# Path counts from a byte copy of the rows, and the early units one block later

### Which function is being tuned?

```python
D = _pairwise_euclidean(small, large)          # 1024 x 1024 for each batch
R = _dtw_cost(D)                               # R[i,j] = D[i,j] + min(up, left, diagonal)
i_idx, j_idx, valid = _backtrack(R, T_small, T_large)
contrib = small[i_idx] * valid[:, None].astype(small.dtype)
expanded = jnp.zeros((T_large, d), dtype=small.dtype).at[j_idx].add(contrib)
...
x = x + _L0_xattn_ref(ctx_1024, _layernorm(x, axis=-1))
x = x + _L0_ffn_ref(_layernorm(x, axis=-1), W_r, W_k, W_v, mu_r, mu_k)
```

### What was edited?

The scan writes the row of its own step, and no longer that of the step before. ScalarE copies the high byte of each mark as a whole number, with no sign taken, into a history of two blocks; TensorE reads each copied column twice in a row, and the two sums share a matmul with an added constant. VectorE waits for ScalarE's copy of a block before it writes over it, no longer for TensorE's count. The sums are rounded with two operations of ScalarE in place of three. A unit is expanded one block later than before, ahead of the row bounds in a block that has both; the last early stage has two of its units in its first block. The final phase waits for the accumulated early results batch by batch.

```diff
-INSIDE = 2.0**15
+INSIDE, BESIDE = 120, 36
...
-UNIT_AT = {STAGE_BLOCK[u // B] - u % B: u for u in range(EARLY)}
+UNITS_AT = {}
+for _u in range(EARLY):
+    UNITS_AT.setdefault(STAGE_BLOCK[_u // B] - max(_u % B + 1 - _u // (EARLY - B), 1), []).append(_u)
...
-        both = part(reg_b, 22720, 2 * pitch, "p (q t w) -> p q t w", FP16, q=2, t=RING)
-        left = both[:, 1]
+        ring_bytes = part(reg_b, 22720, pitch, "p (t w z) -> p t w z", U8, t=RING, w=W + 2)[:, :, :, 1]
+        hist = part(reg_b, 22720 + pitch, W * TB, "p (a t w) -> p a t w", FP16, a=2, w=W)
+        beside = part(reg_b, 22720 + pitch + W * TB, TB, "p (t q) -> p t q", FP16, q=2)
...
             # ScalarE, for each block k
-                if k % 2:
-                    act.activation(left[:, at:at + n, 1:W + 1], ring[:, at - 1:at - 1 + n, 1:W + 1], ACT.Sign)\
-                       .then_inc(left_ready, 1)
-                else:
-                    act.activation(left[:, 0:1, 1:W + 1], ring[:, RING - 1:RING, 1:W + 1], ACT.Sign)
-                    act.activation(left[:, 1:n, 1:W + 1], ring[:, 0:n - 1, 1:W + 1], ACT.Sign).then_inc(left_ready, 1)
+                act.activation(hist[:, k % 2, 0:n], ring_bytes[:, at:at + n, 1:W + 1], ACT.Copy).then_inc(hist_ready, 1)
                 act.wait_ge(cnt_in_psum, i + 1)
...
-                if k in UNIT_AT:
-                    u = UNIT_AT[k]
-                    if u % B == 0:
-                        act.wait_ge(path_in_psum, 1 + u // B)
...
+                for u in UNITS_AT.get(k, ()):
                     if u % B < B - 1 and u:
                         act.wait_ge(early_in_psum, JT * u)
                     for m in range(JT):
                         take_early(u, m)
                         if u % B < B - 1 and m < 3 * UC:
                             path_part(u + 1, m // 3, m % 3)
+                if k in STAGE_BLOCK[:-1]:
+                    stage = STAGE_BLOCK.index(k)
+                    act.wait_ge(path_in_psum, 1 + stage)
...
...
             # TensorE, for each block k
-                pe.wait_ge(left_ready, i + 1)
+                pe.wait_ge(hist_ready, i + 1)
...
+                sums = ps[k % 2][:, 0:2 * n].rearrange("p (t q) -> p t q", q=2)
+                pe.matmul(sums, identb[:, :], beside[:, 0:n], start=True, stop=False)
                 for j in range(W):
-                    last = pe.matmul(ps[k % 2][:, 0:2 * n].rearrange("p (q t) -> p q t", q=2), identb[:, :],
-                                     both[:, :, at:at + n, 1 + j], start=(j == 0), stop=(j == W - 1))
+                    last = pe.matmul(sums, identb[:, :], hist[:, k % 2, 0:n, j].unsqueeze(2).broadcast_to([P, n, 2]),
+                                     start=False, stop=(j == W - 1))
                 last.then_inc(cnt_in_psum, 1)
-                pe.wait_ge(cnt_in_psum, i + 1)
-                pe.sem_inc(ring_free, 1)
+                for u in UNITS_AT.get(k, ()):
+                    early_expand(u)
+                if k in UNITS_AT:
+                    busy(22, 5)
                 if k in STAGE_BLOCK:
                     busy(18, 5)
                     row_counts(STAGE_BLOCK.index(k))
                     busy(14, 5)
-                if k in UNIT_AT:
-                    early_expand(UNIT_AT[k])
-                    busy(22, 5)
...
             # VectorE, for each step t of block k
-                if t % TB == 3 and k < NBLK - 1:
-                    dve.wait_ge(ring_free, NBLK - 1 - k)
-                dve.tensor_tensor_scan(ring_out[:, (t - 1) % RING, 1:W + 2], choice[:, t % RING, :],
-                                       ring[:, t % RING, 1:W + 2], ring[:, t % RING, 0:1],
+                if t % TB == TB - 1 and k < NBLK - 2:
+                    dve.wait_ge(hist_ready, NBLK - 2 - k)
+                dve.tensor_tensor_scan(ring_out[:, t % RING, 1:W + 2], choice[:, t % RING, :],
+                                       ring[:, (t + 1) % RING, 1:W + 2], ring[:, (t + 1) % RING, 0:1],
                                        ALU.max, ALU.mult).then_inc(dve_step, 1)
```

More of the change, by code:

```diff
@@ L9 @@
 FP8E4 = mybir.dt.float8e4
+U8 = mybir.dt.uint8
 FP32R = mybir.dt.float32r
@@ L142, in dtw_ffn_kernel @@
         padm = sb("padm", [P, NT - N], BF16)
-        cmid = sb("cmid", [P, TB])
+        cmid = sb("cmid", [P, 2, TB])
         cnt = sb("cnt", [P, 2, 2, TB])
@@ L246, in dtw_ffn_kernel @@
         bwd_block = sem("bwd_block")
-        left_ready = sem("left_ready")
-        ring_free = sem("ring_free")
+        hist_ready = sem("hist_ready")
         cnt_in_psum = sem("cnt_in_psum")
@@ L415, in _ @@
                     load_choice(k - 2)
-                sp.wait_ge(cnt_rounded, 2 * (i + 1))
+                sp.wait_ge(cnt_rounded, i + 1)
                 sp.dma_start(cnt_h[:, :, TB * k:TB * k + LEN[k]], cnt[:, k % 2, :, 0:LEN[k]])\
@@ L425, in _ @@
                     for b in range(B):
-                        src = bass.AP(cnt_scr.tensor, SEG * b * NT + SKEW * (SEG - 1) + P * STAGES[stage],
-                                      [[NT - SKEW, SEG], [P * NT, 2], [1, P * UC]])
+                        src = bass.AP(cnt_scr.tensor, SEG * b * NT + SKEW * (SEG - 1) + P * STAGES[stage] + 1,
+                                      [[NT - SKEW, SEG], [P * NT - 1, 2], [1, P * UC]])
                         sp.dma_start(cun[SEG * b:SEG * b + SEG], src).then_inc(cun_loaded, 16)
@@ L488, in _ @@
             after(pool.memset(part(reg_b, 22720, 2 * pitch), 0.0))
-            r = (NT - 1) % RING
+            after(pool.memset(beside[:, :, 1], BESIDE))
+            r = NT % RING
             after(pool.memset(ring[:, r, 1:W + 2], GAIN))
@@ L725, in _ @@
                     act.wait_ge(cnt_in_psum, i - 1)
-                if k % 2:
-                    act.activation(left[:, at:at + n, 1:W + 1], ring[:, at - 1:at - 1 + n, 1:W + 1], ACT.Sign)\
-                       .then_inc(left_ready, 1)
-                else:
-                    act.activation(left[:, 0:1, 1:W + 1], ring[:, RING - 1:RING, 1:W + 1], ACT.Sign)
-                    act.activation(left[:, 1:n, 1:W + 1], ring[:, 0:n - 1, 1:W + 1], ACT.Sign).then_inc(left_ready, 1)
+                act.activation(hist[:, k % 2, 0:n], ring_bytes[:, at:at + n, 1:W + 1], ACT.Copy).then_inc(hist_ready, 1)
                 act.wait_ge(cnt_in_psum, i + 1)
                 if i:
-                    act.wait_ge(cnt_rounded, 2 * i)
-                act.activation(cmid[:, 0:n], ps[k % 2][:, 0:n], ACT.Identity, bias=magic[:, 0:1], scale=1.0 / INSIDE)\
-                   .then_inc(cnt_taken, 1)
+                    act.wait_ge(cnt_rounded, i)
+                act.activation(cmid[:, :, 0:n], ps[k % 2][:, 0:2 * n].rearrange("p (t q) -> p q t", q=2), ACT.Identity,
+                               bias=magic[:, 0:1], scale=1.0 / INSIDE).then_inc(cnt_taken, 1)
                 if i >= 2:
                     act.wait_ge(cnt_written[k % 2], 16 * (i // 2))
-                act.activation(cnt[:, k % 2, 1, 0:n], ps[k % 2][:, n:2 * n], ACT.Copy).then_inc(cnt_rounded, 1)
                 act.wait_ge(cnt_taken, i + 1)
-                act.activation(cnt[:, k % 2, 0, 0:n], cmid[:, 0:n], ACT.Identity, bias=magic[:, 1:2])\
-                   .then_inc(cnt_rounded, 1)
-                if k in UNIT_AT:
-                    u = UNIT_AT[k]
-                    if u % B == 0:
-                        act.wait_ge(path_in_psum, 1 + u // B)
[L748 to L753, removed]
+                act.activation(cnt[:, k % 2, :, 0:n], cmid[:, :, 0:n], ACT.Identity, bias=magic[:, 1:2])\
+                    .then_inc(cnt_rounded, 1)
+                for u in UNITS_AT.get(k, ()):
                     if u % B < B - 1 and u:
@@ L759, in _ @@
                             path_part(u + 1, m // 3, m % 3)
+                if k in STAGE_BLOCK[:-1]:
+                    stage = STAGE_BLOCK.index(k)
+                    act.wait_ge(path_in_psum, 1 + stage)
+                    after(act.activation(path[:, :, :, :], ps[4][:, 0:2 * UC * B]
+                                         .rearrange("p (q i b) -> p q i b", q=2, i=UC), ACT.Copy))
+                    if stage:
+                        act.wait_ge(early_in_psum, JT * (B * stage - 1))
+                    for step in range(3 * UC):
+                        path_part(B * stage, step // 3, step % 3)
             def deviation(g):
@@ L958, in _ @@
                 i, at, n = NBLK - 1 - k, TB * (k % 2), LEN[k]
-                pe.wait_ge(left_ready, i + 1)
+                pe.wait_ge(hist_ready, i + 1)
                 if i >= 2:
-                    pe.wait_ge(cnt_rounded, 2 * (i - 1))
+                    pe.wait_ge(cnt_rounded, i - 1)
+                sums = ps[k % 2][:, 0:2 * n].rearrange("p (t q) -> p t q", q=2)
+                pe.matmul(sums, identb[:, :], beside[:, 0:n], start=True, stop=False)
                 for j in range(W):
-                    last = pe.matmul(ps[k % 2][:, 0:2 * n].rearrange("p (q t) -> p q t", q=2), identb[:, :],
```

(28 more changed lines are left out.)

### Where does the old version spend its time?

The page is one execution under the profiler, slowest core; times in us unless marked ns, Lnnn a source line. Parts: engine busy times, 40 slices in busy tenths (PEclk is TensorE's granted clock), DMA queues, the critical chain, the costliest instruction groups (busy, mean ns, idle before and its releaser), DMA issues.

```text
span 1487.8 us, 21239 instructions
## 1 busy us (share of the span) xinstructions
PE 1085.4 (73%) x4573; PEld 705.7 (47%) x4590; DVE 1273.2 (86%) x9613; ACT 598.6 (40%) x926; POOL 181.9 (12%) x191
## 2 busy tenths in 40 slices
PE   6879999846634434430223799899899899999998
PEld 4663343312211113330112456455465688888887
DVE  6689999999999999999999979779582688687673
ACT  4334544334233332210011455544562355555553
POOL 4000000000000000000000011001001234443342
PEclk9888999987867666565555778878878999999999
DMA  8337654546569887463201177477467001010001
GB/s 304 41 44 131 149 131 93 114 72 122 77 159 219 233 226 158 72 179 114 77 20 32 39 178 165 98 175 177 91 149 163 1 29 58 29 58 29 22 22 43
DMA packets 199105, 159.67 MB, mean 107 GB/s; under 512 B 149152, under 2 KB 154272, under 8 KB 195904
## 3 DMA queue, kind: packets, MB, share of 16 engines
q1 hardware_dynamic: 171728, 73.61, 24.0%
q0 software_dynamic: 8048, 42.49, 12.4%
q10 hardware_dynamic: 19200, 42.21, 8.5%
HBM read 80.84 MB, written 52.28 MB: 89 GB/s over the span
## 4 chain that ended last, share of the span: by engine, by line
DVE 51%; PE 33%; ACT 10%; issue 4%; DMA 1%; SPq 0%; POOL 0%; ACTq 0%; POOLq 0%; DVEq 0%
DVE rrow L1130 18%; PE ps L1006 16%; DVE rrow L1126 10%; PE ps L963 6%; DVE reg_b L1134 4%; DVE reg_b L1138 4%; DVE reg_b L1167 4%; DVE mrow L1123 4%; PE ps L951 4%; DVE reg_b L1171 3%; PE ps L988 2%; ACT slot L711 2%; ACT work L707 2%; ACT work L709 2%; PE ps L829 1%
## 5 line engine op out<-in xcount | busy, mean ns | idle before, releaser
L1167 DVE TENSOR_TENSOR_SCAN reg_b<-reg_b 128x33 fp8e4<-128x33 bf16 x1120 | 324.8, 290 | 55.8 <-PEq L967 53.7
L1130 DVE TENSOR_TENSOR_SCAN rrow<-mrow,rrow,reg_b 128x33 f32<-128x33 f32 x1120 | 320.2, 286 | 0.0
L872 PE MATMUL ps<-reg_a,reg_b 128*128 128x512 f32 x448 | 214.2, 622 | 17.1 <-ACT reg_b L613 16.3
L963 PE MATMUL ps<-reg_b,identb 128*128 128x128 f16 (+1 forms) x576 | 129.8, 399 | 130.9 <-ACT reg_b L727 82.8
L1123 DVE TENSOR_TENSOR mrow<-rrow 128x32 f32<-128x32 f32 x1120 | 216.1, 193 | 0.6
L1171 DVE STREAM_SHUFFLE reg_b<-reg_b 128x1 bf16<-128x1 bf16 x1120 | 169.6, 151 | 0.1
L1126 DVE STREAM_SHUFFLE rrow<-rrow 128x1 f32<-128x1 f32 x1120 | 169.4, 151 | 0.2 <-issue 0.2
L963 PEld LDWEIGHTS ps<-reg_b,identb 128*128 128x128 f16 x576 | 67.8, 120 | 192.0 <-issue 51.1
L872 PEld LDWEIGHTS ps<-reg_a,reg_b 128*128 128x128 f32 x448 | 83.8, 197 | 113.8 <-issue 97.9
L626 ACT ACTIVATE reg_b<-reg_b,magic 128x2048 bf16<-128x2048 f16 (+1 forms) x18 | 35.2, 1958 | 216.1 <-DVEq L1122 201.3
L951 PE MATMUL ps<-slot 128*128 128x512 f32 x384 | 112.3, 460 | 12.3 <-ACT slot L711 9.6
(11 more groups left out here) (158 smaller groups left out, 2155.7 us busy)
## 6 DMA issues: line engine op xcount, KB each, us to landing
reg_b<-in_ctx SPq DMA_DIRECT2D x16, 1024.0 KB, 8.8
d_scratch<-reg_b ACTq DMA_DIRECT2D x64, 256.0 KB, 4.7
part_scratch<-halves ACTq DMA_DIRECT2D x32, 512.0 KB, 5.8
slot<-part_scratch POOLq DMA_DIRECT2D x16, 1024.0 KB, 10.0
reg_b<-d_scratch SPq DMA_DIRECT2D x56, 256.0 KB, 7.6
reg_a<-etmp POOLq DMA_DIRECT2D x12, 1024.0 KB, 7.1
reg_a<-reg_b POOLq DMA_DIRECT2D x12, 1024.0 KB, 8.0
choice_scratch<-reg_b ACTq DMA_DIRECT2D x16, 528.0 KB, 5.5
```

The lines of the kernel that those rows point to most:

```text
L872: pe.matmul(ps[q % 4][:, :], ctxT[n % 2][:, k, P * b:P * b + P], xnT[:, k, N * b + C * h:N * b + C * h + C], start=(k == 0), stop=False)
L963: last = pe.matmul(ps[k % 2][:, 0:2 * n].rearrange("p (q t) -> p q t", q=2), identb[:, :], both[:, :, at:at + n, 1 + j], start=(j == 0), s ...
L1130: dve.tensor_tensor_scan(rrow[:, r, 1:W + 2], mrow[:, r, :], dring[:, k % 2, t % TB, :], rrow[:, r, 0:1], ALU.min, ALU.add).then_inc(dve_s ...
L1167: dve.tensor_tensor_scan(ring_out[:, (t - 1) % RING, 1:W + 2], choice[:, t % RING, :], ring[:, t % RING, 1:W + 2], ring[:, t % RING, 0:1], ...
```

### How fast was the old version?

| what | us |
|---|---|
| median of 3 runs | 1491.21 (1491.05 to 1492.65) |
| the profiled execution, its time | 1489.5 |
| the profiled execution, its span | 1487.8 |
| VectorE busy | 1273.2 (86%) |
| TensorE matmul busy | 1085.4 (73%) |
| ScalarE busy | 598.6 (40%) |

### What happened to the run time?

New time over old: 0.9705, so faster.

The changed kernel takes 1447.49 us (median; 1446.18 to 1448.98) against 1491.13 us (1490.98 to 1492.65): a ratio of 0.9705, 95% interval 0.9689 to 0.9722, or 43.6 us less. The profiled execution has a span of 1444.4 us for 1487.8.

A forecast was written before the change was run, and what follows sets the result against it. The prediction took the backward sweep's loop of copy, count, unit and next copy as the bound: 13 counts save 45 us, less 3 us where VectorE binds, so 42 us, with order near zero; 1449 us expected, between 1438 and 1480.

The forecast's parts named there:

- the main cause: Backward sweep: the shorter count carries the sum, dropping from 7.43 to 3.9 us if the repeated column is nearly free.
- the final phase stays: After the backward sweep: the final phase was forecast to stay, adding nothing to the 42 us gain.
- the wait which VectorE lost would buy little: Backward sweep: VectorE's 53.7 us idle for TensorE is not the bound; waiting for the copy alone by itself buys little.
- a count's price goes by column read, and the repeat is nearly free: TensorE's count: 232 ns a matmul for 128 strided columns, 119 ns for 64; with 64 columns read twice, about 0.12 us.
- The term for the count: Backward sweep: 13 counts on the chain save 3.5 us each, 45 us, less 3 us where VectorE binds: 42 us.
- The term for the new order: Stage blocks: a unit fills the counts' round trip, but row work follows and two units fall together later: near zero.
- The price that I had named: Backward sweep, new order of units: two units fall together in a later block, offsetting the filled round trip; near zero overall.
- The strongest way to the other side: Repeated column costs as much as a new one, count 7.7 us, two units add their wait: about 1494 us; slower: 0.07.

### Why was the prediction right, and where two of its terms were off?

The forecast was 1449 us and the time 1447.49 us. The direction and the main cause held; two terms of the sum were off, in opposite ways, and nearly cancelled. That the sum came within 2 us is in part luck. That the final phase stays as it was held as well: from the start of the last count on it is 347.7 us before and 348.8 us after.

**The main cause: each count of the backward sweep costs TensorE half as much, because its 128 columns are now read as 64 neighbouring pairs.** A count matmul went from 232 to 116 ns, a count from 7.4 to about 3.7 us, and 13 of them lie on the loop of copy, count, unit and next copy that paces the sweep. With the same kernel, but the two readings of each column 64 columns apart, a matmul took 222 ns and the kernel 1481.19 us: 33.7 us of the 43.6 us hang on that layout alone, with what follows from it, such as a unit that ran in 8.04 us and not 9.65 us at the higher granted clock. From the other end, the copy and the count put alone into the old order with the old wait took 1455.43 us, 35.5 us less than the 1490.94 us of the kernel before.

**That the wait which VectorE lost would buy little: right.** VectorE stood idle for 53.7 us in the sweep, which looks like the gain. With the old wait put back alone the kernel took 1447.1 us, no more than without it, although VectorE then stood idle 16.6 us for TensorE. With the short count, then, the wait is worth nothing. That it was worth little at the long count too is bounded, not shown by itself: the kernel with the short count undone, but with the new order and without the old wait, was 9.8 us under the kernel before.

**That a count's price goes by column read, and the repeat is nearly free: right.** The bound was the form with 64 columns, 119 ns; the new matmul takes 116 ns. The form with half as many columns (64, in 32 pairs) takes 2.0 / 32 = 63 ns, so the price is now 1.8 to 2.0 ns for each pair and was 1.8 ns for each column. The Trainium skill, SBUF — State Buffer, in "Door 1: The DMA port swizzle", says that consecutive accesses to one 16-byte line reach full bandwidth, with at least two of them to a line, and that a crossing to a new line costs. The trace agrees that a crossing costs: with two different neighbouring columns in place of the repeat a matmul took the same 116 ns, and with the readings in such an order that each column comes from another row of the copy than the one before it 222 ns. It does not show the full bandwidth that the page promises for two hits in a line: a paired column takes 116 / 128 = 0.9 ns, and a contiguous one of the filler matmuls, whose results the kernel does not use, 0.42 ns (39 of them with 512 columns took 8.58 us, 21 took 4.70 us), both at a granted clock of 1.00.

**The term for the count was too large: 42 us forecast, 33.7 and 35.5 us measured.** The step was "13 x 3.5 = 45 us, less 3 us where VectorE's 21.0 us a block now binds". The 3.5 us held. What was too small is what comes back. In the changed kernel VectorE binds two early blocks, in which the counts start 21.0 us apart (887.21 - 866.26 and 908.31 - 887.21) where later plain blocks (those that complete no stage of 256 rows) need about 18: about 6 us, of which ScalarE's waits for VectorE show 3.08 and 2.31 us. And in the stage blocks of the old order the round trip through memory takes some back: with the copy and the count alone the gap over the second stage block grew from 39.0 to 41.0 us although its count was about 3.5 us shorter, mainly because its write of the counts took 6.50 us on the chain where the kernel before had 2.96 us.

**The term for the new order was too small: near zero forecast, 8.3 us measured with the short count.** I had walked through the chain of the old, long count. With the short count and the old wait in both, putting back the old order (row bounds first, then the unit, and each unit one block earlier) took the kernel from 1447.1 to 1455.43 us. In the stage blocks the unit now runs during the round trip through memory, and from the old order to the changed kernel the gap over the second of them falls from 41.0 to 31.5 us. The price that I had named, two units in one block, came too: that block takes 32.8 us in place of 18.3.

At the long count the forecast of near zero seems to have been about right. With the readings apart, the new order and waits took the kernel 9.8 us under the one before (7.8 us between the profiled executions, all of it between the counts of blocks 12 and 0), but most of this is not the order's: from the start of a count to the first matmul of the unit behind it there are 7.72 us in the kernel before (990.73 to 998.45) and 7.18 us with the readings apart (973.04 to 980.22), because the count is 0.25 us shorter and TensorE no longer waits 0.29 us for its own count. By an estimate, 0.54 us in each of nine gaps and the 0.25 us alone in the three stage gaps, that is about 6 us. So the order seems to have become worth something only through the shorter count; an experiment with the order alone on the kernel before was not run.

**The strongest way to the other side did not come.** I had named a repeated column as dear as a new one, so a count of 7.7 us, and with the wait of two units in one block a time of 1494 us. The run with the readings apart has nearly that price, 7.2 us a count, and took 1481.19 us: even then the kernel would not have been slower, since the count came out half a microsecond shorter than in that sum and the two units in one block were paid for in the stage blocks (36.6 us for 22.9 there, 24.9 for 38.0 over the first stage block).

### What carries over to other kernels?

When a group of matmuls with few columns lies on the chain, divide its time by its columns, at two widths if the trace has them: if the price goes by column at a multiple of what contiguous columns cost, the operand's layout is the lever, and putting two columns that are both needed beside each other may cut it, as it halved it here (232 to 116 ns). An engine with much idle time in a loop of three may still not bound it; follow one turn of the loop through the chain of waits before crediting a change with that idle time. And a shorter loop meets what ran beside it sooner: look at which engine and which transfer is next in line before multiplying a saving by its count.

### What did the runs show of the hardware that was not expected?

The price of a count did not follow TensorE's granted clock. In the kernel before a count took 7.41 us at 760.97 us, with a granted clock of 0.50, and 7.42 us at 1140.10 us, with a mean of 0.72 over the count. In the kernel after a count took 3.72 us at 908.31 us, at 0.50, and 3.69 us at 994.62 us, at 1.00. So the array's clock did not set its time; the layout of the columns it read did.

The granted clock itself rose with the shorter count, which I had not counted on. By stretches of the sweep (length; busy us and number of instructions of TensorE's matmuls, its weight loads, VectorE, ScalarE and GpSimd; then the granted clock, the DMA share and GB/s), first the kernel before:

```profile
862.00:929.00 67.00, 64.31 (x256) 39.38 (x260) 55.75 (x514) 34.23 (x50) 7.77 (x10) 0.80 0.74 171
929.00:1140.00 211.00, 194.40 (x775) 115.64 (x783) 154.95 (x1425) 109.36 (x150) 19.68 (x24) 0.81 0.61 141
```

the kernel after:

```profile
848.00:908.00 60.00, 49.21 (x256) 35.05 (x257) 59.57 (x550) 40.56 (x51) 7.48 (x9) 0.90 0.67 154
908.00:1095.00 187.00, 160.42 (x812) 112.53 (x823) 165.05 (x1521) 114.78 (x147) 22.13 (x27) 0.90 0.75 176
```

and the one with the readings apart:

```profile
849.00:914.00 65.00, 62.26 (x258) 39.09 (x259) 64.57 (x597) 39.81 (x51) 6.59 (x9) 0.80 0.61 142
914.00:1132.00 218.00, 193.99 (x814) 121.68 (x825) 158.72 (x1463) 115.14 (x147) 23.02 (x29) 0.81 0.66 151
```

The clock has two levels, 1.2 and 2.4 GHz, and the mean over these stretches is 0.90 of the higher one with the pairs and 0.80 or 0.81 without, at nearly the same instructions. The trace shows where it is lost: in the kernel before it fell inside a count. Over the count at 1118.72 us the granted clock was 1.00 up to 1122.00 us and 0.61 on average from there to 1126.13 us, with TensorE busy all the time, and 0.53 from 1126.44 to 1130.00 us, the start of the unit, which took 9.06 us. Over the matching count and unit of the kernel after, 1080.02 to 1091.00 us, it was 1.00 throughout, and the unit took 7.27 us. Not every count of the kernel after is spared: from 1061.39 to 1065.10 us the mean is 0.80. The unit in the stage block at block 8 took 8.04 us with the pairs, at a mean granted clock of 0.91, and 9.65 us with the readings apart, at 0.75: a second, smaller gain of 1.6 us in such a block that follows the first.

One small load landed much later in the denser schedule. The load of the counts is four transfers of 64 KB. At block 4 it ended 1.86 us after its last issue in the kernel before (at 1046.69 us), where the DMA share over that wait was 0.65, and 9.22 us after it in the kernel after (at 1008.01 us), where the share was 1.03, that is, the DMA engines were busy all the time; with VectorE's old wait put back alone it took 9.46 us. At the last stage block of the kernel after, with a share of 0.41, it took 2.00 us. That the other traffic delayed it is what these numbers suggest; no run took that traffic away.
